# Graph attention: the probability-value product of a quad of heads in one block of eight key tiles

### What is the reference?

```python
q = (x @ Wq.T + bq).reshape(b, n, H, DK).transpose(0, 2, 1, 3)   # k, v alike
logits = jnp.einsum('bhqd,bhkd->bhqk', q, k) / np.sqrt(DK)
logits = logits + jnp.log(jnp.clip(adj, ADJ_MIN, None))[:, None, :, :]
attn = jax.nn.softmax(logits, axis=-1)
out = jnp.einsum('bhqk,bhkd->bhqd', attn, v)
out = out.transpose(0, 2, 1, 3).reshape(b, n, d)
out = out @ Wo.T + bo
return _layer_norm(x + out, gamma, beta)
```

### Which lines change?

The product of a quad is issued in one step, all eight key tiles, in steps 3 and 12. The even spread over steps 1 to 7 and 9 to 15 goes. Matmuls, operands, waits and all other steps stay as they were; the table is the whole change.

```diff
-PV_STEPS = {1: (0,), 2: (1,), 3: (2,), 4: (3, 4), 5: (5,), 6: (6,), 7: (7,)}
+PV_STEPS = {3: tuple(range(KT)), 12: tuple(range(KT))}
...
-                    for kt in PV_STEPS.get(j % HALF, ()):
+                    for kt in PV_STEPS.get(j, ()):
                         if j < HALF and has_prev:
                             values(g - 1, b - 1 if i == 0 else b, 1, kt)
                         if j >= HALF and has_cur:
                             values(g, b, 0, kt)
```

### What does the profiler show before the change?

One profiled execution on the slowest core, in us unless ns is written; L12 is line 12 of the kernel. 1 busy time (PEld: TensorE's weight loads), 2 busy tenths in 40 slices (PEclk: granted clock), 3 DMA queues, 4 the chain that ended last, 5 costly groups with the idle time before them and its releaser, 6 DMA issues.

```text
span 1330.1 us, 31062 instructions
## 1 busy us (share of the span) xinstructions
PE 1267.1 (95%) x10368; PEld 887.4 (67%) x10368; DVE 1034.8 (78%) x1876; ACT 1059.3 (80%) x1844; POOL 432.2 (32%) x359
## 2 busy tenths in 40 slices
PE   5799999999899998999989999899998999999996
PEld 4566676776666775667656676567665676666663
DVE  3788878788687886888868888687887878788883
ACT  3788878888688886888868888687886878889883
POOL 1123223344303343033431334312433223344424
PEclk9899999999899998999989999899998999999998
DMA  8823484246642365333754227533375333652210
GB/s 264 234 96 112 136 208 147 79 132 169 175 128 84 117 183 161 128 95 105 197 151 141 92 100 205 155 121 103 106 189 154 120 113 111 175 152 81 80 33 25
DMA packets 119809, 178.06 MB, mean 134 GB/s; under 512 B 10560, under 2 KB 82752, under 8 KB 119616
## 3 DMA queue, kind: packets, MB, share of 16 engines
q1 hardware_dynamic: 119616, 175.68, 44.5%
HBM read 126.36 MB, written 49.28 MB: 132 GB/s over the span
## 4 chain that ended last, share of the span: by engine, by line
PE 91%; issue 2%; DMA 2%; DVE 1%; ACT 1%; POOL 1%; SPq 1%; POOLq 0%; DVEq 0%; ACTq 0%
PE ring L533 36%; PE attn L553 21%; PE score L497 18%; PE ring L440 6%; PE ring L572 5%; PE ring L451 3%; PE ring L563 2%; DVE proj_out L762 1%; DMA k_stack<-k_parts 1%; ACT proj_out L660 1%; PE proj L440 1%; DMA k_parts<-k_out 0%; POOL normed L917 0%; DMA x_raw<-xT 0%; SPq L264 0%
## 5 line engine op out<-in xcount | busy, mean ns | idle before, releaser
L677 ACT ACTIVATE neg_logits<-neg_logits,neg_max 128x1024 f32<-128x1024 f32 x512 | 591.7, 1156 | 59.6 <-DVE neg_max L792 29.7
L533 PE MATMUL ring<-ident,neg_logits 128*128 128x128 f32 x4096 | 631.8, 278 | 5.0 <-DVE proj_out L762 3.7
L792 DVE CUSTOM_DVE_ANT_0 neg_logits<-score,log_adj 128x1024 f32<-128x1024 f32 x512 | 621.2, 1215 | 17.3 <-PE score L497 16.2
L533 PEld LDWEIGHTS ring<-ident,neg_logits 128*128 128x128 f32 x4096 | 488.7, 142 | 203.1 <-issue 75.1
L728 ACT COPY probs_T<-ring 128x512 f32<-128x512 f32 x608 | 345.4, 585 | 130.4 <-PE ring L533 122.4
L849 DVE COPY probs_T<-ring 128x512 f32<-128x512 f32 x416 | 287.4, 691 | 170.4 <-PE ring L533 162.2
L497 PE MATMUL score<-k_stack,q_stack 128*128 128x512 f32 x1024 | 371.0, 444 | 37.8 <-issue 25.5
L553 PE MATMUL attn<-probs_T,v_sb 128*32 128x256 f32 x4096 | 313.2, 390 | 0.7 <-ACT probs_T L728 0.7
L897 POOL TENSOR_SCALAR adj_in<-adj_in 128x1024 f32<-128x1024 f32 x64 | 176.6, 2776 | 44.9 <-DMA adj_in<-adj 44.9
L497 PEld LDWEIGHTS score<-k_stack,q_stack 128*128 128x128 f32 x1024 | 157.8, 195 | 41.9 <-issue 36.6
L942 POOL TENSOR_TENSOR x_bo<-x_bo,bo_row 128x512 f32<-128x512 f32 x32 | 41.0, 1281 | 415.0 <-DMA x_bo<-x 415.0
(11 more groups left out here) (56 smaller groups left out, 751.4 us busy)
## 6 DMA issues: line engine op xcount, KB each, us to landing
adj_in<-adj SPq DMA_DIRECT2D x64, 512.0 KB, 4.3
k_stack<-k_parts SPq DMA_DIRECT2D x128, 256.0 KB, 5.0
q_stack<-q_parts SPq DMA_DIRECT2D x256, 128.0 KB, 2.7
k_parts<-proj_out SPq DMA_DIRECT2D x28, 512.0 KB, 2.8
q_parts<-proj_out SPq DMA_DIRECT2D x28, 512.0 KB, 2.7
x_raw<-xT SPq DMA_DIRECT2D x16, 512.0 KB, 3.7
x_bo<-x SPq DMA_DIRECT2D x32, 256.0 KB, 2.9
out<-normed SPq DMA_DIRECT2D x32, 256.0 KB, 2.6
```

The source lines that it names most:

```text
L533: mm = nc.tensor.transpose(bank[:, k * P:(k + 1) * P], neg_logits[j % LSLOTS][:, kt * P:(kt + 1) * P], ident[:])
L677: nc.scalar.activation(neg_logits[j % LSLOTS][:], neg_logits[j % LSLOTS][:], ACT.Exp, bias=neg_max[j % LSLOTS][:], scale=-1.0, accum_out=r ...
L792: nc.vector.tensor_tensor_reduce(neg_logits[j % LSLOTS][:], score[j % 2][:], log_adj[t][:], -1.0, NEVER, ALU.add, ALU.min, neg_max[j % LSL ...
```

### How long did it take before?

| | |
|---|---|
| median of 3 runs | 1335.65 us |
| span of the profiled execution | 1330.1 us |
| PE busy | 1267.1 us (95%) |
| VectorE (DVE) busy | 1034.8 us (78%) |
| ScalarE (ACT) busy | 1059.3 us (80%) |
| chain that ended last | PE 91%: ring L533 36%, attn L553 21%, score L497 18% |
| attn matmuls L553 | x4096, 390 ns of one, busy 313.2 us |
| exponential L677 on ACT | x512, 1156 ns of one |
| copies to `probs_T` on ACT, L728 | x608, 585 ns of one |

### Faster or slower?

The edit saved 0.77% of the run time.

The changed kernel takes 1324.26 us (median of 4 runs, 1323.09 to 1326.68) against 1334.7 us before (4 runs beside it): a ratio of 0.9923, 95% interval 0.9908 to 0.9938. It is faster, by 10.4 us where some 65 were forecast. The profiled execution took 1322.5 us. These are the page's lines after: busy times, the chain that ended last, and the costliest groups.

The account below looks back on a forecast made before the run. TensorE was taken to bound the loop; its 111 us saving alone would give about 1224 us. With VectorE's idling and 1.5 us for alternating limits, 39.2 us per pair, 2 us gained in each of 32, gave 1270 us, range 1238 to 1308.

Parts of the forecast that it names:

- TensorE bounds the loop before the change: In 600 to 640 us TensorE is busy all 40.00 us, VectorE 33.74 and ScalarE 34.16.
- A block costs 0.14 us to enter and 0.15 us to leave, so 111 us of TensorE time go: Product blocks: one per quad in place of seven saves 6 x 0.29 x 64 = 111 us, all on the chain.
- VectorE has about two steps of work in store, 3.8 us, so it idles 1.3 us per quad: Step with the block: TensorE needs 5.1 us, VectorE's store covers at most 3.8 us, so some 1.3 us idle per quad.
- Only VectorE's busy time counts beside TensorE's: Per pair of query tiles: VectorE 34.8 us busy plus 2.6 idle, 37.4 us, set against TensorE's 37.7 us; ScalarE not summed.
- the 41.2 us per pair of the forecast: Loop time per pair of query tiles before the change, from which TensorE's 3.5 us saving was taken.
- Taking turns costs 1.5 us more: Per pair: TensorE limits steps with projections and blocks, VectorE and ScalarE the bare ones; about 1.5 us added, giving 39.2 us.
- The way to the other side: VectorE and ScalarE idle through each 3.6 us block; 64 x 2.0 us lost, about 1350 us; slower by over 0.3%: chance 0.06.
- The rivals: From the experiments: VectorE and ScalarE bound the loop however spread, or copies of projection results are waited for; no chances given.

### Why was the prediction right in direction and wrong in size?

The forecast was 1270 us (1238 to 1308), the measured time is 1324.26 us, against 1334.7 us before.

**The main cause.** The product of a quad (four heads, one pair of query tiles) now comes as one block, and this saved TensorE about the time that was forecast. But nine tenths of the saving turned into waiting. In a block of 3.6 us ScalarE and VectorE finish what they have in store and then stand idle for 2.56 and 2.44 us in the mean, 64 times. In the bare steps after it, those without a product, they are the slower engines (1.35 us of TensorE's work against 1.6 us on ScalarE and 1.9 us on VectorE), so they can't catch up and TensorE waits for them. What shows it: with logits and exponential cut to half their length the same regrouping took 86.6 us off (1330.62 to 1244.05 us), where at full length it takes off 10.4; and the cut alone gave the spread form only 3 us.

**"TensorE bounds the loop before the change": right.** With 0.4 to 0.5 us less work in each unit (one head and one query tile) on both other engines the kernel in its old form went from 1333.6 to 1330.62 us only.

**"A block costs 0.14 us to enter and 0.15 us to leave, so 111 us of TensorE time go": right.** A block of 64 matmuls lasts 3.59 us, about 8 x 0.43 + 0.14, and the four transposes behind it take 0.59 us, as before. With the logits and the exponential cut to half, where TensorE hardly waits, its busy total is 101.5 us less with one block than with seven (1269.1 to 1167.6 us), and the time 86.6 us less. The Trainium skill, TensorEngine Tiling (Array Packing), Key Properties, says that a change of tiling mode drains the engine. The product runs on 32 columns of the array and its neighbours on 128, and the 0.29 us per block of this trace agrees with that, though no run here separates a drain from other costs of the change of shape.

**"VectorE has about two steps of work in store, 3.8 us, so it idles 1.3 us per quad": this step failed, and most of the error comes from it.** I took the most that three ring banks and scores three units ahead could hold. The wait was right: the next bank that VectorE copies is ready when the block, the four transposes behind it, the next scores and the next four transposes are through, 5.1 us after the block's start, as forecast. The store was not: it never exceeded 2.3 us on VectorE at any of the 64 blocks, and was 2.0 us on ScalarE at the block shown. So they idled 2.44 and 2.56 us in the mean, about twice the forecast. At the block shown VectorE held the last 0.4 us of one logits instruction, one copy and one more logits instruction. Why it never held more, no run tests.

**"Only VectorE's busy time counts beside TensorE's": this failed too.** The sum set VectorE's busy share plus its idle against TensorE's demand and left ScalarE out, which was busier (34.16 us against 33.74 in the 40 us that the forecast went by). Redone as the forecast did it, with the measured idle, VectorE's sum is 34.8 + 2 x 2.44 = 39.7 us per pair in place of 37.4, and ScalarE's (34.16 / 40 of 41.2 us) 35.2 + 2 x 2.56 = 40.3 us. Against the forecast's 41.2 us before, that is a gain of 0.9 us per pair, or 29 us in all by this estimate, in place of 65; measured were 10.

**ScalarE's time and its idle give the pairs as measured.** No trace has the 41.2 us per pair of the forecast: the span over 32 pairs is 41.6 us with the prologue and the half-clock stretches in it, and a pair at the full clock took 39.2 us with projections and 34.9 us without. Of these ScalarE was busy 32.9 and 31.4 us before. With 5.1 us of idle at two blocks that makes 38.0 and 36.5 us; measured were 38.8 us and 36.2 to 36.9 us. So where ScalarE had 6.3 us per pair to spare the change wins a little, and where it had 3.6 us it loses 1.5 us. "Taking turns costs 1.5 us more" was a guess at what is left; by this working less than 1 us is.

**The block is added to the path.** With six of the eight key tiles of each block left out, 165 us of TensorE work, the kernel took 1192.92 us, 131 us less: four fifths of a block's length come on top of a loop that the other engines pace. In 32 us of it without projections ScalarE was busy 31.09 us.

**The way to the other side was named rightly as a mechanism** (engines dry in the block, TensorE waiting in bare steps), put at a loss of 2.0 us for each of 64 blocks and given a chance of 0.06. By the medians the loss was (111 - 10) / 64 = 1.6 us per block. It deserved the place of the likeliest case.

**The rivals.** The waits for projection results did grow (TensorE's transposes waited 22.3 us for VectorE's copies of them, 3.7 before). But the pairs that lost are those without any projection, 35.0 us before and 36.2 to 36.9 us after. And with logits and exponential cut to half, where the steps behind the projections are just as bare, 86.6 of 111 us came through, so what such waits cost whatever the load is 24 us at most. Two half blocks, some of them placed behind the projections, took 1320.72 us, against 1314.66 us placed elsewhere, but this changed TensorE's waits for VectorE's copies of the results from 13.0 to 11.0 us only.

The four sizes of a block in order: seven blocks per quad 1333.4 to 1334.7 us, four blocks of two tiles 1299.22 us, two of four 1314.66 us, one of eight 1324.26 us, while TensorE's saving by the rows is 0, 56, 93 and 111 us. VectorE's next copy comes 1.5 us after the end of a block (four transposes, scores, four transposes), so it has to bridge 2.5, 3.4 and 5.1 us, with 2.3 us in store: the first nearly fits, the others do not. This is a reading of the rows, and the idle seen agrees: ScalarE stood 0.3 to 0.5 us at a block of two tiles and 0.8 us at one of four. How much of the last few us is a matter of where a block stands stays open; no second placement of the twos or the single block was run.

The Trainium skill, Perfetto Trace Analysis, Optimization Strategy, says that interleaving stretches with different most-contended engines may help. The runs agree in part: the single block, which interleaves least, is 25 us slower than four small ones (1324.26 against 1299.22 us), though it asks less of TensorE. The seven-block form, which interleaves most, is the slowest of all, because every block has its 0.29 us.

### What carries over to other kernels?

Work that only one engine does is filler for the moments in which that engine would otherwise wait; when it is gathered into a block, ask what the others hold in store when the block starts, by looking at the timeline, and not what the buffers could hold. Then set the idle of a block against what the busiest neighbour has to spare: ScalarE, busy nine tenths of the time in the pairs without projections, had 3.6 us per pair to spare and idled 5.1 us at two blocks, and the rest was lost. Where a block has a fixed cost, look for the size between: here pairs of tiles took 34 us off, the whole quad 10.

### What did the runs show of the hardware?

Alternating products on 32 columns with transposes on 128 columns cost TensorE about 0.29 us for each block of products, on the way in and out, at the full granted clock. That is two thirds of a key tile's own 0.43 us, and going from seven blocks per quad to one is worth 111 us of 1335 us by the rows, 101.5 us by TensorE's busy total where it hardly waits. The many short waits of TensorE after the change, with a busy time down from 119.91 to 108.86 us in 120 us, did not lower the granted clock, which stayed at 1.00 (2.4 GHz) in that stretch.
